# A two-layer decoder on one core: softplus work moved between VectorE and GpSimd, expert affinities split around the last attention outputs, the last layer norm on three engines

## What was changed

Block 1: for quarters 1 to 3 GpSimd computes the lost part of the softplus and, after VectorE's sum, dt times u and the reset of dt at time 0; VectorE keeps two operations. The negation of A moves to ScalarE, the copy of the positions to GpSimd.

Blocks 5 and 6: six tiles are transposed ahead of output(0), and their affinities are computed between output(0) and output(1), into columns of a bank that the outputs do not use. The seventh follows output(1), the eighth stands behind the first group of the shared experts. VectorE, not GpSimd, computes the inverse roots of the last two tiles.

The end: each tile's sums have a semaphore of their own. VectorE weighs and adds those of tiles 0 to 4; those of 5 to 7 are weighed by ScalarE and added by GpSimd. The statistics of all eight go through one inverse root, then VectorE normalises tiles 0 to 3 and ScalarE 4 to 7, which it also stores.

```diff
@@ -71,6 +71,7 @@
 NOWHERE = 1 << 20
 WROW = 3 * KD * EF
 WB6 = 5
+ALONE = 5
 LOADS6 = ((0, 1), (1, 4), (4, 12), (12, 22), (22, TILES))


...
@@ -424,11 +425,16 @@
         c_in = [sem(f"c_in{n}") for n in range(4)]
         w6_in = [sem(f"w_in{n}") for n in range(WB6)]
         o_out = [sem(f"o_out{n}") for n in range(3)]
-        yy_in = [sem(f"yy_in{n}") for n in range(2)]
         S = {n: sem(n) for n in SEMAPHORES.split()}

         block = ctx.enter_context(nc.Block())

+
+        def sums_in(i):
+
+            if i < 5:
+                return rows_in[i], 32
+            return w6_in[i - 5], 16 * (len(range(i - 5, TILES, WB6)) + 1)

         @block.sync
         def _(sp):
...
@@ -510,8 +516,8 @@
                 sp.wait_ge(o_out[n], 16 * len(range(n, TILES, 3)))
             yy = rows_to.rearrange("(c t p) d -> p c t d", c=2, p=P)
             for i in range(NT):
-                sp.dma_start(YY6[:, :, i, :], yy[:, :, i, :]).then_inc(yy_in[i // 4], 16)
-            for i in range(NT):
+                sp.dma_start(YY6[:, :, i, :], yy[:, :, i, :]).then_inc(sums_in(i)[0], 16)
+            for i in range(NT // 2):
                 sp.wait_ge(S["x_ready"], 5 * NT + i + 1)
                 sp.dma_start(out[i * P:(i + 1) * P, :], X[:, i, :]).then_inc(S["stored"], 16)
             sp.wait_ge(S["stored"], 16 * NT)
...
@@ -883,7 +889,15 @@
                         output(i - 1)
                 output(NT - 1)

+            def affinities(tiles):
+                for i in tiles:
+                    for k in range(KD):
+                        mm = pe.matmul(psum[:, 0, D + i * NE:D + (i + 1) * NE], XT[:, k, i * P:(i + 1) * P], wa6[:, k, :],
+                                       start=(k == 0), stop=(k == KD - 1))
+                return mm
+
             def cross2():
+                pe.wait_ge(ld["moe"], 16 * 5)
                 pe.wait_ge(ld["attn"], 16)
                 pe.wait_ge(S["ot4_copied"], NT)

...
@@ -939,12 +953,16 @@
                             pe.wait_ge(S["at_copied"], QH * b)
                             pe.wait_ge(S["p5_ready"], 2 * QH * b)
                         for h in range(QH):
-                            mm = pe.matmul(psum[:, m, 0:D], AT[:, h, m * P:(m + 1) * P], woT[:, h, :],
+                            mm = pe.matmul(psum[:, m + 2 * (b == B), 0:D], AT[:, h, m * P:(m + 1) * P], woT[:, h, :],
                                            start=(h == 0), stop=(h == QH - 1))
                         mm.then_inc(S["out_ps"], 1)

                     if b == B:
+                        pe.wait_ge(S["at_copied"], QH * B)
+                        pe.wait_ge(S["tr_copied"], 12 * B)
+                        turn_x(5, range(NT - 2))
                         output(0)
+                        affinities(range(NT - 2))
                         output(1)
                         break
                     if b == 0:
...
@@ -1052,16 +1070,6 @@
                                 turn(n)

             def experts():
-                pe.wait_ge(ld["moe"], 16 * 5)
-                turn_x(5, range(NT - 1))
-                for i in range(NT):
-                    if i == NT - 1:
-                        turn_x(5, [i])
-                    for k in range(KD):
-                        mm = pe.matmul(psum[:, 0, i * NE:(i + 1) * NE], XT[:, k, i * P:(i + 1) * P], wa6[:, k, :],
-                                       start=(k == 0), stop=(k == KD - 1))
-                mm.then_inc(S["aff_ps"], 1)
-
                 def shared_up(g):
                     n, e = g // NSH, g % NSH
                     if g >= 2:
...
@@ -1125,7 +1133,11 @@
                     pe.matmul(psum[:, 6 + j % 2, 0:D], Y6[:, j % 3, :], W6[:, j % WB6, 2 * KD * EF:WROW],
                               start=True, stop=True).then_inc(S["o6_ps"], 1)

+                turn_x(5, [NT - 2])
+                affinities([NT - 2])
                 shared_up(0)
+                turn_x(5, [NT - 1])
+                affinities([NT - 1]).then_inc(S["aff_ps"], 1)
                 shared_up(1)
                 ranks()
                 shared_up(2)
...
@@ -1199,14 +1213,16 @@
                         act.wait_ge(S["side_copied"], PLACE["dt", 2 * k + 1] + 1)
                     if k > 0:
                         act.wait_ge(S["spe_used"], k)
+                    if k > 1:
+                        act.wait_ge(S["low_ready"], k - 1)
                     act.activation(spe, SPZ[k], ACT.Abs).then_inc(S["act_step"], 1)

                 def softplus_exp(k):
-                    act.wait_ge(S["act_step"], 2 * k + 2)
+                    act.wait_ge(S["act_step"], 2 * k + 4)
                     act.activation(SPE, SPE, ACT.Exp, scale=-1.0).then_inc(S["act_step"], 1)

                 def softplus_log(k):
-                    act.wait_ge(S["act_step"], 2 * k + 3)
+                    act.wait_ge(S["act_step"], 2 * k + 5)
                     act.activation(quarter(DTU, k), spe, ACT.Ln, bias=one).then_inc(S["spl_ready"], 1)

                 def take_dt(m):
...
@@ -1529,7 +1545,7 @@
             def experts():
                 turn_x(5)
                 act.wait_ge(S["aff_ps"], 1)
-                act.activation(AFF.rearrange("p t e -> p (t e)"), psum[:, 0, 0:NT * NE], ACT.Exp, scale=-1.0)\
+                act.activation(AFF.rearrange("p t e -> p (t e)"), psum[:, 0, D:D + NT * NE], ACT.Exp, scale=-1.0)\
                    .then_inc(S["aff_exp"], 1)
                 for g in range(2 * NSH):
                     e = NE + g % NSH
...
@@ -1560,6 +1576,18 @@
                        .then_inc(S["ge6_ready"], 1)
                     if j + 2 < TILES:
                         rows(j + 2)
+
+                for i in range(ALONE, NT):
+                    act.wait_ge(*sums_in(i))
+                    for c in range(2):
+                        act.activation(YY6[:, c, i, :], YY6[:, c, i, :], ACT.Copy, scale=PW[:, i, c:c + 1])\
+                           .then_inc(S["yy_scaled"], 1)
+                act.wait_ge(S["nbias_ready"], 4 * NT + 1)
+                for i in range(NT // 2, NT):
+                    act.activation(X[:, i, :], X[:, i, :], ACT.Identity, scale=rstd[:, i:i + 1],
+                                   bias=nbias[:, i - NT // 2:i - NT // 2 + 1]).then_inc(S["x_last"], 1)
+                    act.wait_ge(S["x_last"], i - NT // 2 + 1)
+                    act.dma_start(out[i * P:(i + 1) * P, :], X[:, i, :]).then_inc(S["stored"], 16)

             act.wait_ge(consts_ready, 1)
             act.activation(std[:, 0:1], one, ACT.Identity, scale=one).then_inc(S["act_step"], 1)
...
@@ -1661,10 +1689,20 @@

                 spe = SPE.rearrange("p (m t) -> p m t", m=2)

+                def softplus_sum(k):
+                    dt, dtu, spz = quarter(DT, k), quarter(DTU, k), SPZ[k]
+
+                    dve.wait_ge(S["spl_ready"], k + 1)
+                    dve.scalar_tensor_tensor(out=spz, in0=spz, scalar=0.0, in1=dtu,
+                                             op0=ALU.max, op1=ALU.add).then_inc(S["spe_used"], 1)
+                    dve.wait_ge(S["low_ready"], k)
+                    dve.wait_ge(S["spe_used"], k + 1)
+                    dve.tensor_tensor(dt, spz, dt, ALU.add).then_inc(S["dt_made"], 1)
+
                 def softplus_out(k):
                     dt, dtu, spz = quarter(DT, k), quarter(DTU, k), SPZ[k]

-                    dve.wait_ge(S["act_step"], 2 * k + 3)
+                    dve.wait_ge(S["act_step"], 2 * k + 5)
                     step(dve.tensor_scalar(dt, spe, 1.0, 1.0, ALU.add, ALU.subtract))
                     settle()
                     step(dve.tensor_tensor(dt, spe, dt, ALU.subtract))
...
@@ -1726,7 +1762,7 @@
                     if k > 0 and st == 2:
                         gate_y(k - 1)
                     if k < 3 and st == 8 + (k == 1):
-                        softplus_out(k + 1)
+                        softplus_sum(k + 1)
                 gate_y(3)
                 dve.wait_ge(ld["x"], 16)

...
@@ -1874,7 +1908,7 @@
                 def add(i):

                     dve.wait_ge(S["out_ps"], 4 * NT + i + 1)
-                    dve.tensor_tensor(X[:, i, :], X[:, i, :], psum[:, i % 2, 0:D], ALU.add).then_inc(S["x_added"], 1)
+                    dve.tensor_tensor(X[:, i, :], X[:, i, :], psum[:, i % 2 + 2 * (i >= NT - 2), 0:D], ALU.add).then_inc(S["x_added"], 1)
                     spread(5, i)

                 for b in range(B):
...
@@ -1956,10 +1990,11 @@
                             rope(b + 1, h - 12)
                     dve.wait_ge(S["at_ps"], QH * (b + 1))
                     dve.tensor_copy(AT[:, QH - 1, :], psum[:, 6, 0:L]).then_inc(S["at_copied"], 1)
-                add(NT - 2)
-                add(NT - 1)
-                apply_norm(5, NT - 2)
-                apply_norm(5, NT - 1)
+                for i in (NT - 2, NT - 1):
+                    add(i)
+                    dve.wait_ge(S["ln_var"], NT + i + 1)
+                    inverse_root(rstd[:, i:i + 1], mv[:, i, 1:2], 1.0, LN_EPS).then_inc(S["ln_rstd"], 1)
```

(90 more changed lines are left out.)

## The program it belongs to

```python
# block 1, per channel (512) and state (16), in time
dt = softplus(dt_r @ W_dt.T + b_dt)
dA = exp(dt[..., None] * A);  dBu = dt[..., None] * Bm[:, :, None, :] * u[..., None]
h = dA_t * h + dBu_t;  y = einsum('bds,bs->bd', h, C_t)
y = (y + u * D) * silu(z)
# block 5
out = concat(heads) @ Wo.T;  x = layernorm(x + out)
# block 6
aff = sigmoid(x @ wa);  topk_p, topk_i = top_k(aff, 2);  topk_p /= sum(topk_p)
routed = sum over the two experts of topk_p * expert(x)
x = layernorm(x + (x + shared(x) + routed))
```

## Baseline

| | before |
|---|---|
| median of 3 runs (lowest to highest) | 1206.16 us (1204.53 to 1210.3) |
| profiled execution, its own time | 1211.62 us |
| its span | 1209.8 us |
| granted TensorE clock, mean | 0.916 |
| busy: TensorE, VectorE, ScalarE, GpSimd | 1031.3, 754.6, 621.8, 496.8 us |
| chain that ended last: TensorE, VectorE, issue, DMA | 37%, 23%, 7%, 4% |
| block 1's steps | about 45 to 285 us |
| last outputs of block 5 | 1053.1 to 1067.2 us |
| VectorE's work after the last rows came back | from 1188.4 us |

### Its profile

One profiled execution on the slowest core, in us unless ns is written; L12 is line 12 of the kernel. 1 busy time (PEld: TensorE's weight loads), 2 busy tenths in 40 slices (PEclk: granted clock), 3 DMA queues, 4 the chain that ended last, 5 costly groups with the idle time before them and its releaser, 6 DMA issues.

```text
span 1209.8 us, 14641 instructions
## 1 busy us (share of the span) xinstructions
PE 1031.3 (85%) x4522; PEld 676.2 (56%) x4522; DVE 754.6 (62%) x1725; ACT 621.8 (51%) x1584; POOL 496.8 (41%) x725
## 2 busy tenths in 40 slices
PE   7798878787787899888899989998999899996980
PEld 2446556666444447653466646664666556663860
DVE  3688989894788113788477557655675567434335
ACT  6776868890554311334676356644574466410430
POOL 3966756682044741032423362235232532035450
PEclk9758888998887999998999999998999999989995
DMA  3142322230990000100000000000000000004963
GB/s 111 38 146 59 120 65 75 67 110 25 358 276 1 1 1 0 33 1 1 1 1 1 1 1 1 1 1 0 1 1 1 0 1 1 1 0 167 302 211 104
DMA packets 36766, 69.10 MB, mean 57 GB/s; under 512 B 3849, under 2 KB 21261, under 8 KB 35921
## 3 DMA queue, kind: packets, MB, share of 16 engines
q1 hardware_dynamic: 34432, 63.96, 16.8%
q0 software_dynamic: 2256, 4.21, 1.0%
HBM read 58.69 MB, written 17.72 MB: 63 GB/s over the span
## 4 chain that ended last, share of the span: by engine, by line
PE 37%; DVE 23%; issue 7%; DMA 4%; ACT 4%; POOL 4%; SPq 0%; POOLq 0%; DVEq 0%
PE psum L1012 6%; PE psum L1036 5%; PE psum L776 5%; PE psum L942 5%; PE psum L908 4%; DVE arena L1926 4%; DMA rows_to<-arena 3%; DVE arena L1937 3%; PE psum L1025 3%; PE psum L784 2%; ACT arena L1330 2%; POOL arena L2221 2%; DVE arena L1762 2%; DVE arena L1905 2%; DVE arena L1899 2%
## 5 line engine op out<-in xcount | busy, mean ns | idle before, releaser
L2221 POOL TENSOR_TENSOR arena<-arena 128x1024 f32<-128x1024 f32 x64 | 151.7, 2388 | 68.4 <-DVE arena L1723 39.4
L2264 POOL TENSOR_TENSOR arena<-arena 128x512 f32<-128x512 f32 x48 | 52.7, 1099 | 252.4 <-DVE arena L1905 252.1
L1926 DVE TENSOR_REDUCE arena<-psum 128x1 f32<-128x512 f32 x128 | 87.9, 687 | 63.5 <-PE psum L1012 63.4
L1036 PE MATMUL psum<-arena 128*128 128x256 f32 x512 | 122.2, 380 | 5.6 <-ACT arena L1520 5.6
L1012 PE MATMUL psum<-arena 128*128 128x512 f32 x256 | 125.4, 616 | 0.0
L1036 PEld LDWEIGHTS psum<-arena 128*128 128x128 f32 x512 | 96.3, 189 | 45.0 <-issue 26.9
L1520 ACT ACTIVATE arena<-psum 128x512 f32<-128x512 f32 x128 | 74.2, 598 | 60.5 <-PE psum L1025 58.7
L1723 DVE TENSOR_TENSOR_SCAN arena<-arena,psum 128x1024 f32<-128x1024 f32 x39 | 87.9, 2275 | 24.1 <-PE psum L629 17.7
L1505 ACT ACTIVATE arena<-psum,arena 128x512 f32<-128x512 f32 x128 | 98.6, 781 | 7.9 <-DVE arena L1928 7.8
L1899 DVE TENSOR_TENSOR arena<-arena 128x512 f32<-128x512 f32 x48 | 33.9, 706 | 93.5 <-issue 38.7
L1025 PE MATMUL psum<-arena 128*128 128x128 f32 x512 | 75.7, 278 | 16.3 <-DVE arena L1937 12.4
(11 more groups left out here) (282 smaller groups left out, 2224.0 us busy)
## 6 DMA issues: line engine op xcount, KB each, us to landing
arena<-bc_rows SPq DMA_DIRECT2D x64, 256.0 KB, 3.3
arena<-experts_of SPq DMA_DIRECT2D x31, 384.0 KB, 4.2
experts_of<-in_moe SPq DMA_DIRECT2D x3, 2048.0 KB, 22.7
arena<-in_attn SPq DMA_DIRECT2D x1, 5408.0 KB, 25.2
rows_of<-arena SPq DMA_DIRECT2D x1, 3983.5 KB, 42.0
arena<-in_ffn SPq DMA_DIRECT2D x1, 3136.0 KB, 10.7
arena<-in_in SPq DMA_DIRECT2D x4, 512.0 KB, 5.5
arena<-in_ctx SPq DMA_DIRECT2D x1, 2048.0 KB, 9.6
```

Source lines behind the costliest of these rows:

```text
L1036: mm = pe.matmul(psum[:, 6, 0:L], v[:, (h // 4) * HD:(h // 4 + 1) * HD], PT5[:, kt, :], start=(kt == 0), stop=(kt == KT - 1))
L1926: step(dve.tensor_reduce(nmax[:, g % 4:g % 4 + 1], bank(2 * (h % 2) + m), AX.X, ALU.max, negate=True))
L2221: pool.tensor_tensor(HC[:, it % 3, :].rearrange("p (m t) -> p m t", m=2), H[:, it % 3, :].rearrange("p (m t) -> p m t", m=2), CB[:, it % 4 ...
```

## Measured

| | before | changed |
|---|---|---|
| median (lowest to highest), runs | 1207.97 us (1204.53 to 1210.3), 4 | 1194.01 us (1192.9 to 1196.63), 4 |
| profiled execution, its span | 1211.62, 1209.8 us | 1193.77, 1191.8 us |
| granted TensorE clock, mean | 0.916 | 0.928 |
| VectorE, GpSimd, ScalarE busy | 754.6, 496.8, 621.8 us | 744.1, 525.1, 626.7 us |

A forecast was written before the change was run, and what follows sets the result against it. The prediction took VectorE as block 1's tightest engine. It added 8 us from block 1, 0 from the affinities and 6 from the end to 14 us saved, giving 1192 us, with a range of 1183 to 1201.

The forecast's parts named there:

- about 16 us leave VectorE, I count 8: Block 1: three quarters each take 5.3 us from VectorE, about 16 us in all, of which 8 us come back.
- sums of TensorE that come later: Block 1: TensorE's later sums delay the transposes that release scans, so not all 16 us come back; no size of its own.
- scans that wait for the chain: Block 1: some scans wait for the chain and not for VectorE, so not all 16 us come back; no own size.
- one lump of 5.3 us a round: Block 1: the lost part (1.30 + 2.58 us) and dt times u (1.47 us) leave VectorE in each of three quarters.
- GpSimd's 7 to 8 us a round: Block 1: GpSimd gains two products and a scalar operation each time, up to 24 us, which its idle time holds.
- about cancel, 0 within 3 us: Around the affinities: bubbles removed and VectorE's later picking offset each other, 0 us, within 3 us either way.
- the second group alone would hide the picking: Before the expert slots: VectorE's picking starts later, hidden by the shared experts' second group instead of both groups.
- I count 6 us: The end: VectorE starts some 3 us earlier, one inverse root and three tiles' sums leave it; 6 us gained.
- The strongest way to the other side: Block 1: everything waits for GpSimd, its 24 us on the path, total 1214 us; slower by over 0.5%: chance 0.05.

## Review

### Why the prediction was right in its sum and partly wrong in its reasons

The main cause of the measured 14 us is the time between scans that VectorE got free in block 1: with block 1's part undone the kernel took 1203.11 us instead of 1194.01, 9.1 us more. The second is the end: undone alone it cost 6.0 us (1200.01 us). The affinities are worth 0.8 us in the times, which is within their spread, and 1.4 us in the traces. The prediction had 8, 6 and 0 and came to 1192 us with a range of 1183 to 1201; the changed kernel took 1194.01 us, against 1207.97 before.

**Block 1, "about 16 us leave VectorE, I count 8".** The size was right: the stretch from the first to the last scan went from 228.0 to 219.4 us. The 16 is 15.4: the 1.47 us taken for dt times u was a mean over four products, of which one with 2.20 us lies ahead of the scans, and the three that moved took 1.23 us each. The prediction halved this for three reasons. One, VectorE's remaining operations stretching while GpSimd works, the trace shows: the sum that stayed on VectorE went from 1226 to 3241 ns, three times 2.0 us. The other two, sums of TensorE that come later and scans that wait for the chain, do not show: outside the three gaps in which the softplus is made, the scans took 201.2 us before and 200.0 after. How much to take off was not worked out from rows, so it is partly luck that 8 met 8.6. What it missed is that the two things that moved are not alike. It counted the lost part of the softplus and dt times u as one lump of 5.3 us a round. With only dt times u on GpSimd the scans took 219.7 us, the whole gain; with only the lost part there they took 231.6 us, worse than the 227.3 us with neither. These are single executions, but four with both parts moved lie between 218.1 and 220.6 us. The lost part was three quarters of the work that left VectorE (1.30 + 2.58 of 5.1 us) and brought nothing that shows above this spread. On GpSimd it takes 3.65 + 2.36 us, it makes VectorE wait 3.0 us once, and it makes GpSimd late, so that its next product stands beside VectorE's sum. The step that failed is the one that weighed GpSimd's 7 to 8 us a round against its idle time and found that this holds them. They were 8.4 us (3.65 + 2.36 + 2.37), and the idle time did hold them (GpSimd's idle time in front of its products fell from 68.4 to 31.4 us), but what counted was not whether GpSimd had room, it was which of VectorE's operations its work then ran beside.

The Trainium skill, in "SBUF — State Buffer", section "Who interferes with whom", states that a VectorE instruction with two SBUF inputs contends with a GpSimd instruction that reads SBUF, and that the one that comes later is blocked until the other is done, not slowed. The trace agrees: VectorE's sum took 1.23 us alone and 3.19 us, 2.0 us more, when it began just after a product of GpSimd of 2.36 us had got under way, and the scans, with one operand in PSUM, kept their 2.28 us.

**The affinities, "about cancel, 0 within 3 us".** Right within its margin. All affinities were there 27.0 us after the last copy of the heads' outputs, 1.4 us later than before (25.6), as expected from the group of the shared experts that now stands in front of the last tile. The ranks nevertheless came earlier, 31.5 us after that copy (1072.88) where it had been 34.4 (1086.98), since one group instead of two runs between the affinities and them. VectorE, which had waited 2.80 us for the ranks, now takes them 2.1 us after they begin instead of 0.6, and so the slots come only 1.4 us earlier. The prediction held that the second group alone would hide the picking; it does not quite, TensorE waits 1.41 us for it. What it had no term for is the clock: before, the clock was granted at 0.52 and 0.54 of full speed from 1072 to 1083 us, under the last affinities and the first of the two groups in front of the ranks; after, it is 1.00 up to the ranks, and the slow stretch lies behind the ranks, where the slots don't wait for it. The two groups in front of the ranks had taken 9.50 us; one at the full clock takes 3.68 us. With the affinities put back alone the slow stretch lies in front of the ranks again, and the way to the slots took 38.6 us, as before, instead of 37.2.

**The end, "I count 6 us".** Right in size: 28.3 us from the first load of the sums to the end became 22.5. The prediction gave three reasons: an earlier start, one inverse root, and three tiles that leave VectorE. The start came 4.1 us earlier after the first load, where it had said some 3. The first two together carry 4.9 us; how they share it was not measured. The third is worth little. With all eight tiles on VectorE, and the other two reasons kept, the same stretch took 23.4 us, and the whole kernel 1192.73 us in its one run, no more than the changed one. The tiles that ScalarE weighs and GpSimd adds arrive 1.7 us too late for VectorE's statistics, in two waits, and ScalarE normalises and sends off a tile in 1.03 us, where VectorE normalises one in 0.35 us.

**The strongest way to the other side**, GpSimd becoming the one that all wait for in block 1, did not happen. VectorE waited for GpSimd's work on the softplus once, 3.0 us. What the kernel with only the lost part on GpSimd shows is another way to lose: its scans took 4.3 us longer than with neither part moved, by one wait of 3.4 us for GpSimd and by two operations of VectorE in each round, the sum and dt times u, that took 3.24 and 3.27 us beside GpSimd's products instead of 1.23.

### What to carry to other kernels

Before moving an elementwise operation from VectorE to GpSimd, look at what VectorE will run at the same time: if that reads two operands from SBUF, the two wait for each other and the move may free nothing, as here with the lost part of the softplus. Prefer to move what comes last in VectorE's chain and has a long time until it is needed (dt times u here) over what comes first and is waited for. And where loads come tile by tile, a wait for each tile and one short chain of small operations for all tiles was worth more here (4.9 us, the two together) than two further engines (0.9 us in the traces, nothing in the times).

### What the runs showed of the hardware that was not expected

GpSimd's scalar operation on 128 x 1024 float32 values, an add and a subtract of constants, takes 3.65 us, longer than its product of two tensors of that shape at 2.36 us; on VectorE the same scalar operation took 0.68 us when nothing stood beside it. The Trainium skill, in "GPSIMD Engine Reference", section "3.1 Elementwise — side-by-side cycle accounting", gives 4497 ns against 2293 ns for an add of two tensors of 2048 columns, a ratio of 1.96; here the ratio for 1024 columns is 2.36 to 1.23 us, 1.92, and it agrees. The scalar operation's ratio in this trace, 5.4, is far larger.

The lower level of TensorE's clock, 1.2 of 2.4 GHz, appeared in both kernels near the hand-over from block 5 to block 6. Worked out from the mean clock of each stretch, it lasted some 10 us before (0.52 over 5 us and 0.54 over 6) and some 7 us after (0.86 over 3 us and 0.50 over 6). In the changed kernel it began within 3 us in which TensorE was busy for 0.71 us; before, in the 5 us ahead of it TensorE was busy for 3.60 us. Where the stretch falls changed with the order of the work: ahead of the ranks before and with the affinities put back alone, behind them in the changed kernel.
